# The end of the front reordered: last squares, first rows' load, marks, gates and table reading

**Trace summary.** One profiled execution on the slowest core, in us unless ns is written; L12 is line 12 of the kernel. 1 busy time (PEld: TensorE's weight loads), 2 busy tenths in 40 slices (PEclk: granted clock), 3 DMA queues, 4 the chain that ended last, 5 costly groups with the idle time before them and its releaser, 6 DMA issues. The chain is left out here.

```text
span 768.3 us, 11534 instructions
## 1 busy us (share of the span) xinstructions
PE 701.1 (91%) x3696; PEld 601.7 (78%) x3697; DVE 433.5 (56%) x945; ACT 300.3 (39%) x647; POOL 345.6 (45%) x328
## 2 busy tenths in 40 slices
PE   4999686395999999999999999999999999999994
PEld 3556575394988998889889988988899789889883
DVE  6365876563446643646556546547464466465472
ACT  5346785521242422613424324226133434342360
POOL 4000244626631854045747630757456218557452
PEclk9998899599999999999999999999999999999998
DMA  8300162544213322142143221331422133121110
GB/s 305 131 1 1 46 235 84 172 149 115 70 48 131 101 73 57 15 166 89 54 157 104 71 54 46 119 109 49 168 90 70 37 130 101 53 43 37 56 33 26
DMA packets 39131, 69.07 MB, mean 90 GB/s; under 512 B 13229, under 2 KB 26420, under 8 KB 38044
## 3 DMA queue, kind: packets, MB, share of 16 engines
q1 hardware_dynamic: 24508, 40.07, 14.9%
q0 software_dynamic: 13200, 28.10, 13.0%
q10 hardware_dynamic: 1360, 0.27, 0.2%
HBM read 53.13 MB, written 23.59 MB: 100 GB/s over the span
## 5 line engine op out<-in xcount | busy, mean ns | idle before, releaser
L854 ACT ACTIVATE sg<-ps 128x384 f32<-128x384 f32 (+3 forms) x160 | 83.7, 523 | 342.3 <-PE ps L1057 342.3
L1091 PE MATMUL ps<-w_use,act_h 128*128 128x512 f32 (+1 forms) x536 | 194.4, 402 | 7.3 <-DVE part L1505 5.8
L1484 DVE TENSOR_TENSOR hm<-sg,ps 128x384 f32<-128x384 f32 (+3 forms) x160 | 94.9, 594 | 173.2 <-ACT sg L854 150.0
L646 POOL DMA_INDIRECT out_dram<-part,put x80 | 81.8, 1022 | 238.9 <-DVE part L1505 229.3
L1093 PE MATMUL ps<-w_use,act_l 128*128 128x256 f32 (+1 forms) x536 | 152.3, 284 | 0.0
L1055 PE MATMUL ps<-xl_short,w_use 128*128 128x384 f32 (+2 forms) x384 | 128.4, 334 | 6.2 <-DVE hm L1484 4.3
L1056 PE MATMUL ps<-xh_short,w_use 128*128 128x384 f32 (+2 forms) x384 | 127.2, 331 | 0.0
L1057 PE MATMUL ps<-xh_short,w_use 128*128 128x384 f32 (+2 forms) x384 | 127.1, 331 | 0.0
L1091 PEld LDWEIGHTS ps<-w_use,act_h 128*128 128x128 f32 (+1 forms) x536 | 100.9, 188 | 32.8 <-DVE part L1505 6.0
L1472 DVE TENSOR_TENSOR act_l<-hm,act_h 128x384 fp32r<-128x384 f32 (+3 forms) x160 | 117.4, 734 | 1.8
L1055 PE MATMUL ps<-xl_long,w_use 128*128 128x512 f32 x256 | 101.5, 396 | 1.9 <-PEq L1109 1.8
(11 more groups left out here) (225 smaller groups left out, 855.0 us busy)
## 6 DMA issues: line engine op xcount, KB each, us to landing
stage_up<-in_L_ffn_W_dram SPq DMA_DIRECT2D x34, 512.0 KB, 5.3
stage_down<-in_L_ffn_W_dram SPq DMA_DIRECT2D x14, 512.0 KB, 4.9
xs<-in_x_dram SPq DMA_DIRECT2D x4, 1024.0 KB, 11.9
out_dram<-xs SPq DMA_DIRECT2D x4, 1024.0 KB
token_rows<-hn SPq DMA_DIRECT2D x4, 1024.0 KB, 5.8
rows<-token_rows,take POOLq DMA_INDIRECT x83, 2.8
part<-out_dram,put POOLq DMA_INDIRECT x80, 2.8
out_dram<-part,put POOLq DMA_INDIRECT x80, 2.4
```

The lines of the kernel that those rows point to most:

```text
L646: pool.indirect_dma_start(out_rows, bass.IndirectOffsetOnAxis(ap=put[:, at_col:at_col + 1], axis=0), part[c][:, t, :], None, bounds_check= ...
L854: act.activation(sg[f % 2][:, 0:n], p_g[f % 2][:, 0:n], ACT.Silu).then_inc(sg_ready, 1)
L1091: pe.matmul(p_y[t % 2][0:m, :], act_h[:, f, ts], w2_use[:, f, :, :].rearrange("p h d -> p (h d)"), start=(f == 0), stop=False)
L1484: dve.tensor_tensor(hm[f % 2][:, 0:n], sg[f % 2][:, 0:n], p_u[f % 2][:, 0:n], ALU.mult)\
```

**Starting point.**

| what | us |
|---|---|
| median of three runs | 772.4 |
| the profiled execution, its own time | 770.01 |
| its span in the trace | 768.3 |
| TensorE busy (share of the span) | 701.1 (91%) |
| VectorE, ScalarE, GpSimd busy | 433.5, 300.3, 345.6 |
| first rows' load issued on the queue of SyncE | 140.84 |
| first hidden matmul of the expert loop starts | 149.20 |
| gates done on VectorE; their four transfers issued | 160.13; 160.17 to 163.99 |
| `take` written by VectorE | 169.80 |
| stretch from 150 to 176: TensorE busy, at granted clock | 23.88, 0.91 |
| stretch from 260 to 768: TensorE busy, at granted clock | 491.32, 0.99 |

**Task.**

```python
x = x + xattn(layernorm(x), ctx, lens, W_in, b_in, g_res, g_init)   # front
h = layernorm(x)
logits = clip(h @ Wr)                        # router, 8 experts
top_v, top_i = top_k(logits, 2); top_p = softmax(top_v)
pos = running count of each expert, in order of tokens
kept = pos < 1280
xe[expert, pos] = h[token]                   # gathered rows
y  = (silu(xe @ W1) * (xe @ W3)) @ W2
out[token] = x[token] + sum of top_p * kept * y
```

**Modification.** The squares of pairs 13, 14 and 15 no longer wait for the next pair's residual; the last normalisations of batch 2 come before the squares of pair 15. The count that says how many batches the first rows need is taken two pairs' steps sooner, and the load of the first rows stands ahead of the stores of the last batch's x and of batch 2's tokens on the queue. The marks of batch 2 (`mark_lane` makes `hot_lo`, `mark_tile` `hot_id`) are made around the last residual, and those of batch 3 right after the placing; batch 2 is tabulated before the last offsets, batch 3 before slice 2. The split of the first rows stands inside the last placing. Gates are weighed ahead of slice 1 and the table is read ahead of slice 3, on VectorE, in the first expert.

```diff
@@ SyncE
             keep_x1(0)
-            for b in range(1, B):
+            for b in range(1, B - 1):
                 keep_x1(b)
                 keep_tokens(b - 1)
             sp.wait_ge(needs_ready, 1)
             wait_scatters()
             sp.dma_start(rows[FIRST][:, :, 0:D], first_slots.rearrange("(t p) d -> p t d", p=P))\
               .then_inc(first_in, 16)
+            keep_x1(B - 1)
+            keep_tokens(B - 2)
             keep_tokens(B - 1)
@@ ScalarE
                 if b and m >= 2:
-                    normalise2(b - 1, range(3 * (m - 2), 3 * (m - 1)))
+                    normalise2(b - 1, range(3 * (m - 2), 3 * (m - 1) if g + 1 < G else J))
...
             spread(G - 1)
             root2(B - 1)
-            normalise2(B - 2, range(6, J))
             normalise2(B - 1, range(J))
@@ TensorE
+            tabulate(B - 2)
             pe.wait_ge(x1_ready, PAIRS * B)
             offsets(B - 1)
             turn_rows(0, 0, early=True)
...
                         if c == FIRST and f == 2:
                             with pe.If(e < 1):
-                                tabulate(2)
-                        if c == FIRST and f == 4:
-                            with pe.If(e < 1):
-                                tabulate(3)
+                                tabulate(B - 1)
@@ VectorE
-            def place(b):
+            def place(b, meanwhile=None):
...
                 dve.tensor_tensor(first_at[:, b, :], sidx[:, 0, :], sidx[:, 1, :], ALU.min).then_inc(sidx_ready, 1)
+                if meanwhile:
+                    meanwhile()
                 flat = sidx[:, :, :].rearrange("p k j -> p (k j)")
...
+            def mark_lanes(b):
                 if b >= 2:
                     dve.wait_ge(tab_done, b - 1)
                 dve.wait_ge(at_ready, b + 1)
                 dve.wait_ge(hot_ready, 3 * b)
-                mark(dve, b)
+                mark_lane(dve, b)
+
+            def mark_slots(b):
+                mark_lanes(b)
+                mark_tile(dve, b)
+
+            def count_needs():
+                dve.tensor_scalar(unmet[:, :], p_off[0:1, 1, 0:B - 1, 0], float(CHUNKS[FIRST][1]), None, ALU.is_lt)\
+                   .then_inc(unmet_ready, 1)
+                dve.wait_ge(unmet_ready, 1)
+                ch.link(dve.tensor_reduce(unmet_sum[:, :], unmet[:, :], AX.X, ALU.add))
+                dve.tensor_scalar(needs[:, :], unmet_sum[:, :], 1.0, None, ALU.add).then_inc(needs_ready, 1)
...
                 residual(g)
-                if g:
+                if 0 < g < G - 2:
                     mean2(g - 1)
+                if g >= G - 3:
+                    mean2(g)
...
-            mean2(G - 1)
-            dve.tensor_scalar(unmet[:, :], p_off[0:1, 1, 0:B - 1, 0], float(CHUNKS[FIRST][1]), None, ALU.is_lt)\
-               .then_inc(unmet_ready, 1)
-            dve.wait_ge(unmet_ready, 1)
-            ch.link(dve.tensor_reduce(unmet_sum[:, :], unmet[:, :], AX.X, ALU.add))
-            dve.tensor_scalar(needs[:, :], unmet_sum[:, :], 1.0, None, ALU.add).then_inc(needs_ready, 1)
+                if g == G - 2:
+                    count_needs()
+                    mark_lanes(B - 2)
+                if g == G - 1:
+                    mark_tile(dve, B - 2)
 
             variance2(B - 1)
             scale2(B - 1)
             choose(B - 1)
-            place(B - 1)
...
-            low_rows(0, 0)
+            place(B - 1, lambda: low_rows(0, FIRST))
             dve.tensor_copy(counts[:, :], p_off[0:1, 1, B - 1, :]).then_inc(counts_ready, 1)
+            mark_slots(B - 1)
...
-            mark_slots(2)
-            def mark_last_slots():
-                mark_slots(B - 1)
...
-                        if c == FIRST and f in (1, 2, 5):
+                        if c == FIRST and f in (1, 3):
                             with dve.If(e < 1):
-                                {1: mark_last_slots, 2: weigh_gates, 5: read_table}[f]()
+                                {1: weigh_gates, 3: read_table}[f]()
```

More of the change, by code:

```diff
@@ L454, in slice_stage, with each, mark_lane, mark_tile @@
             return stage_up[:, :, f * P:(f + 1) * P]
[L456 to L462, removed]
+        def each(x, n):
+            return x.unsqueeze(1).to_broadcast([P, n, KJ])
+        def mark_lane(eng, b):
+            eng.tensor_tensor(hot_lo[b % 2][:, :, :], iota_k[:, :, :], each(at[:, b, 0, :], P), ALU.is_equal)\
                .then_inc(hot_ready, 1)
-            eng.tensor_tensor(by_id[:, :, :], iota_k[:, 0:ET, :], over(at[:, b, 1, :], ET), ALU.is_equal)\
+        def mark_tile(eng, b):
+            by_id = hot_id[b % 2]
+            eng.tensor_tensor(by_id[:, :, :], iota_k[:, 0:ET, :], each(at[:, b, 1, :], ET), ALU.is_equal)\
                .then_inc(hot_ready, 1)
@@ L1357, in place @@
                 dve.tensor_copy(at[:, b, :, :], part_i[:, :, :]).then_inc(at_ready, 1)
-            def mark_slots(b):
+            def mark_lanes(b):
                 if b >= 2:
```

**Estimate beforehand.** TensorE was not taken as the limit: first results wait through VectorE for GpSimd's fetches, which `take` releases. Terms of 1.7, 3.4, 2.4 and 4.3 us sum to 11.8, less 0.2 given back: 760.8 us, between 757.5 and 764.0.

**Effect.** The kernel now needs 1.2% less time.

The changed kernel takes 763.62 us (median of 4 runs, 762.30 to 763.89) against 773.31 us of the kernel before in the same comparison (4 runs, 772.38 to 776.51). The ratio is 0.9876, with a 95% interval of 0.9844 to 0.9908, so it is faster by 7.1 to 12.1 us. The forecast was 760.8 us, in a range from 757.5 to 764.0.

A forecast was written before the change was run, and what follows sets the result against it.

The forecast's parts named there:

- What bounds the stretch: First expert's first results: TensorE waits for VectorE, VectorE for GpSimd's fetched rows; the time moves as `take` moves.
- Squares and normalisations: Front's end: pair 14's squares and five normalisations no longer precede pair 15; variance starts near 135.2 instead of 136.91 us: 1.7 us.
- The first rows' load: Before the first rows' transposes: load issued at about 131 us has landed, so the 3.38 us wait goes: 3.4 us.
- Table matmuls out of the loop and two slices less: First expert's loop: batch 2's table matmuls leave, 2.4 us; table read ahead of slice 3 instead of 5, 4.3 us.
- Given back: VectorE, ahead of the last residual: the lane marks cost 0.2 us of the gain.
- The gates: First expert: gates move sooner and should land just before `take`; if later, a microsecond or two is lost.
- the base: Time of the kernel before, 772.4 us, from which the forecast took its sum.
- The rival, the low clock through the whole first chunk: New stops leave TensorE at half clock through the first chunk: 8 us more than the gain, about 780 us; slower 0.02.

**Why the prediction was right, and why the time came out 2.8 us above it.**

The cause of the gain is that the table of places is read sooner. VectorE's `take` releases a line of thirteen indirect transfers on GpSimd, the last three of which bring the partial rows that the first result tiles need. VectorE's residual of the last pair but one, in this part the residual, is a point that both kernels reach by the same work. `take` starts 41.86 us behind it before the change and 29.62 after it, 12.24 us sooner. From the residual to the first matmul of the third result tile, which ends TensorE's wait for those rows, the trace takes 62.33 us before the change and 50.50 after it, 11.83 us less. The forecast gain was 11.8 us, less 0.2 given back.

- **What bounds the stretch.** The forecast said that TensorE isn't the limit there, and that the time moves as `take` moves. Shown from both sides: with only the table's reading put back two slices the stretch grew by 5.43 us, though no work of TensorE had changed, and 1.1 us of that came ahead of the edit; in the kernel before, with only the reading moved one slice ahead, it shrank by 2.94 us, of which 2.1 are the slice; and with 4.39 us of matmuls added to TensorE ahead of the wait, TensorE still waited 2.43 us.
- **Squares and normalisations, forecast 1.7 us.** The forecast let the squares for the last pairs' variance, and five normalisations of batch 2, go sooner. VectorE's totals of the last batch came 12.20 us after the residual instead of 13.84, 1.64 us sooner. The variance starts at 140.29 us with no idle time ahead of it, held by VectorE's marks, as the forecast had it. Put back alone, the squares and two of the normalisations moved the totals by 2.1 us and the whole stretch by 3.04 us. One reading was wrong: the 4.82 us of idle time that the forecast gave to the squares of pair 14 stand ahead of those of pair 13. The squares of pair 14 waited 1.93 us; they started 5.39 us behind the residual before the change and 1.02 us after it. The term took its size from the start of the variance, so the number wasn't touched by this.
- **The first rows' load, forecast 3.4 us.** The forecast let this load, which stood behind two stores on its queue, land before the transposes of the first rows need it. The transposes start 12.88 us after the residual instead of 17.89, of which 3.37 us are the load's and 1.64 the totals'. The count of needed batches is ready one pair's step sooner (its last instruction starts 3.28 us behind the residual instead of 5.76). Half of the term isn't the load's place in the queue: with that put back alone TensorE waited 1.55 us for the rows, and the transposes started 1.68 us later. The normalisations that end sooner bring the rest, so the terms for the squares and for the load aren't independent.
- **Table matmuls out of the loop and two slices less, forecast 2.4 and 4.3 us.** The forecast took the table matmuls of batch 2 out of the loop over experts and let the table be read two slices sooner. From the loop's first matmul to `take` it took 20.60 us before and 13.39 after, 7.21 us less instead of 6.7. Some 0.4 us of this is the clock and no term of the forecast: the loop starts at the lower clock, with matmuls 0.32 us apart instead of 0.175, and 14 ran so after the change and 17 before. With batch 2's table matmuls put back into the loop alone the stretch grew by 4.05 us.
- **Given back, forecast 0.2 us.** This was for the marks that VectorE makes ahead of the last pair's residual. No run shows the term: that residual came 4.74 us behind the one before it after the change and 4.50 before it, but 4.73 in a kernel with the old front and 5.83 in one with the new. From `take` to the third tile it took 20.88 us instead of 20.47, 0.4 us that the forecast hadn't seen. The gates, of which the last was issued at 159.0 us and which took 2.7 to 3.1 us to land, were there by about 162.1 us, just before `take`, at 162.7 us, as forecast.
- **How much is luck.** The terms came as forecast to within about half a microsecond, and the sum to within 0.2 us. That last agreement is luck: over eight traces 9 to 19 matmuls at the start of the loop ran at the lower clock, a difference of some 1.4 us in the same stretch.
- **The step that missed: the base.** The forecast took its sum off 772.4 us, and so supposed that the front ahead of the change takes the same time in every run. It doesn't: eight traces, one of each kernel, come to the same residual between 126.75 and 133.66 us. The kernel before was at 127.94 us in its trace, and at 132.16 with only the table's reading moved, which lies behind that point; so the lateness comes without the change. In the profiled pair it hides 5.1 of 11.8 us, and the spans differ by 6.1 us only. Of the 2.8 us between forecast and time, 0.9 are the base itself (773.3 us in the comparison, not 772.4) and 1.9 a gain that came out at 9.7 us (7.1 to 12.1) and not at 11.6. The interval holds 11.6 us, and whether the missing 1.9 us are chance or a small loss elsewhere can't be told from these times. Behind the third tile nothing was gained or lost (578.03 and 578.65 us).
- **The rival, the low clock through the whole first chunk,** didn't come: the granted clock from 150 us to the end of that chunk was 0.90 after the change and 0.91 before. What it describes exists, though: with 32 table matmuls in a row the next slice ran at half clock for some 3.5 us, and the stretch grew by 1.6 us more than the matmuls took.

**What to carry to other kernels.**

Follow the wait that ends last back to what releases the line of transfers, and price a change by how far it moves that release. Work on the engine that only waits costs nothing there until the wait is used up, but it can cost elsewhere: 24 matmuls added ahead of such a wait cost 18.1 us behind it. Where two changes act on one event (here the squares and the load's place on the start of the first rows' transposes), undoing one can show less than its term (1.7 of 3.4 us for the load) and undoing the other more (2.1 of 1.7 us for the squares). When times of one kernel spread as far as the change is large, fix two points in the trace, one ahead of the change and one behind the last wait that it can move, and compare the stretches between them; then look in that stretch, too, for what differs where nothing was edited.

**What the runs showed of the hardware.**

The front's drift goes with TensorE's clock. Stretches of the front in the kernel before (granted clock is the number behind the busy times, after it the DMA share and GB/s):

```profile
40.00:60.00 20.00, 19.38 (x84) 11.68 (x82) 13.29 (x40) 8.64 (x19) 0.00 (x0) 1.00 0.01 1
60.00:80.00 20.00, 20.00 (x91) 13.42 (x90) 12.36 (x47) 11.26 (x31) 0.00 (x0) 0.83 0.00 1
...
90.00:100.00 10.00, 8.82 (x57) 7.64 (x55) 6.86 (x13) 8.84 (x23) 7.39 (x6) 1.00 0.69 251
...
120.00:130.00 10.00, 7.37 (x45) 5.69 (x44) 7.28 (x35) 3.82 (x13) 2.52 (x3) 0.87 0.34 110
```

and in the changed kernel:

```profile
40.00:60.00 20.00, 20.00 (x64) 11.04 (x62) 9.82 (x32) 4.74 (x10) 0.00 (x0) 0.83 0.00 1
60.00:80.00 20.00, 18.90 (x100) 13.28 (x100) 14.65 (x45) 14.83 (x37) 0.00 (x0) 1.00 0.00 1
...
90.00:100.00 10.00, 8.82 (x49) 7.24 (x48) 8.07 (x21) 8.60 (x19) 5.66 (x5) 0.84 0.54 172
...
120.00:130.00 10.00, 10.00 (x48) 7.76 (x45) 3.81 (x16) 5.85 (x20) 4.42 (x5) 0.67 0.35 110
```

TensorE does the same matmuls in this front, with short stops between them, and the stretches at the lower of the two clocks (1.2 instead of 2.4 GHz) fall in other places in each execution: between 60 and 80 us in one, between 40 and 60 and between 120 and 130 in the other. A stretch at the lower clock delays all that waits for its matmuls. An estimate of what that costs, from 20 to 130 us, is TensorE's busy time in each 5 us times the missing share of the clock: 7.3 us in the kernel before, which comes to the residual of the last pair but one at 127.94 us, and 10.7 us in the changed kernel, which comes there at 133.05. Over eight traces the estimate lies between 5.1 us in the earliest to arrive (126.75) and 11.0 us in the latest (133.66), though one with 9.2 us was early too (127.76). So the clock accounts for most of the 6.9 us by which the arrivals differ, and not for all. The Trainium skill (TensorE: Matmul & The Clock Gate, Part 1) says that an idle array falls to half its clock, and that the same kernel meets the slow clock differently from run to run; the rows agree with the second.

Two more numbers were not expected. A block of 24 matmuls on TensorE that seven experts only jump over cost 18.1 us behind the third result tile, with 42 packets of instruction loads instead of 10, while the blocks of 16 and of 32 table matmuls in the same loop cost nothing that shows (578.0 to 578.7 us behind that tile); what makes the difference stays open. And in one trace 32 matmuls of 128 by 80 in a row, with TensorE busy all along, were followed by twelve matmuls at half clock, 0.32 us apart instead of 0.175.
